# One Softplus call in place of Relu, Exp, Log and a maximum, in a selective scan kernel

### Which function is being tuned?

```python
def _mamba_block(u, ...):
    ...
    xc = silu(conv(xs) + conv_b)
    dbc = xc @ W_x
    dt, Bm, Cm = (dbc[..., :R], dbc[..., R:R + N], dbc[..., R + N:])
    delta = jax.nn.softplus(dt @ W_dt + b_dt)
    A = -jnp.exp(A_log)
    dA = jnp.exp(delta[..., None] * A)
    dBx = delta[..., None] * Bm[:, :, None, :] * xc[..., None]
    ...                      # h: scan over the tokens of h = dA * h + dBx
    y = jnp.einsum('blen,bln->ble', h, Cm) + Dp * xc
    y = y * jax.nn.silu(z)
    return y @ W_out
```

### Which lines change?

ScalarE's Softplus function reads the PSUM bank and writes `delta` at once. Its table set is loaded at slot 24, ahead of the first call, and the set with Exp and Log is loaded after the second call at slot 25 instead of after the second `tz`; each stage so has three table loads where it had two. VectorE's maximum is gone, and GpSimd's product stands at slot 27 instead of 28. The decays of slot 24 stand between the two Softplus calls and run with the Softplus set loaded.

```diff
                 DVE_AT = {("yg", 0): 4, ("yg", 1): 5, ("res", 0): 8, ("u", 0): 9, ("xc", 0): 19,
-                          ("xc", 1): 19, ("g", 0): 20, ("g", 1): 22, ("delta", 0): 26, ("delta", 1): 27}
+                          ("xc", 1): 19, ("g", 0): 20, ("g", 1): 22}
                 ACT_AT = {("sq", 0): 8, ("rms", 0): 9, ("xs", 0): 11, ("xs", 1): 11, ("weights", 0): 11, ("th", 0): 16,
-                          ("th", 1): 19, ("tz", 0): 21, ("tz", 1): 21, ("dbc", 0): 22, ("min", 0): 24, ("exp", 0): 24,
-                          ("min", 1): 24, ("log", 0): 24, ("exp", 1): 25, ("log", 1): 25, ("ct", 0): 29}
+                          ("th", 1): 19, ("tz", 0): 21, ("tz", 1): 21, ("dbc", 0): 22, ("sp", 0): 24, ("sp", 1): 25, ("ct", 0): 29}
...
-                POOL_AT = {("floats", 0): 7, ("dx", 0): 28, ("dx", 1): 28}
+                POOL_AT = {("floats", 0): 7, ("dx", 0): 27, ("dx", 1): 27}
...
                                 act.activation(g[:, par, pair(p), :], bank("z", w, p), ACT.Tanh).then_inc(tz_done, 1)
-                                if p == PAIRS - 1:
-                                    act.preload_act_table_set("natural_log_exp_and_others")
...
-                            elif kind == "min":
-
+                            elif kind == "sp":
+
+                                if p == 0:
+                                    act.preload_act_table_set("softplus")
                                 act.wait_ge(dl_mm, n)
-                                act.activation(delta[:, par, pair(p), :], bank("dl", w, p), ACT.Relu, scale=-1.0,
-                                               bias=eps[:, 2:3]).then_inc(p_min, 1)
-                            elif kind == "exp":
-                                act.wait_ge(p_min, n)
-                                act.activation(delta[:, par, pair(p), :], delta[:, par, pair(p), :], ACT.Exp, scale=-1.0,
-                                               bias=eps[:, 2:3]).then_inc(p_exp, 1)
-                            elif kind == "log":
-                                act.wait_ge(p_exp, n)
-                                act.activation(delta[:, par, pair(p), :], delta[:, par, pair(p), :], ACT.Ln,
-                                               bias=1.0).then_inc(p_log, 1)
+                                act.activation(delta[:, par, pair(p), :], bank("dl", w, p), ACT.Softplus).then_inc(delta_done, 1)
+                                if p == PAIRS - 1:
+                                    act.preload_act_table_set("natural_log_exp_and_others")
...
-                            elif kind == "delta":
-                                dve.wait_ge(p_log, n)
-                                dve.tensor_tensor(flat(delta[:, par, pair(p), :]), flat(delta[:, par, pair(p), :]),
-                                                  flat(bank("dl", w, p)), ALU.max).then_inc(delta_done, 1)
```

More of the change, by code:

```diff
@@ L33, in build @@
     EPS, EPS_MLSTM, FFN_SCALE = 1e-5, 1e-6, 1.0 / 127.0
-    SOFTPLUS_MAX = 16.0
     DBC = R + 2 * N
@@ L56, in build @@
         ident = sb(top, "ident", [P, P])
-        eps = sb(top, "eps", [P, 3])
+        eps = sb(top, "eps", [P, 2])
         v1 = sb(top, "v1", [P, LC, NH, DH + 1])
@@ L137, in _ @@
                         pool.memset(eps[:, 1:2], EPS_MLSTM).then_inc(const_set, 1)
-                        pool.memset(eps[:, 2:3], SOFTPLUS_MAX).then_inc(const_set, 1)
                         pool.memset(mean_mat[:], 1.0 / D)
@@ L279, in build @@
                 b_spread = [sem(f"b_spread_{k}") for k in range(B_GROUPS)]
-                dl_mm, p_min, p_exp, p_log, delta_done, dx_done = (
-                    sem("dl_mm"), sem("p_min"), sem("p_exp"), sem("p_log"), sem("delta_done"), sem("dx_done"))
+                dl_mm, delta_done, dx_done = sem("dl_mm"), sem("delta_done"), sem("dx_done")
                 ct_mm, ct_done = sem("ct_mm"), sem("ct_done")
```

### What does the profiler show before the change?

How to read it: one execution, slowest core, us unless ns; L and a number is a source line. 1 busy time by engine, 2 the same in 40 slices (tenths; PEclk the granted TensorE clock), 3 DMA queues, 4 the chain that set the end, 5 groups by cost and what they waited for, 6 DMA issues and landing times. The chain is left out here.

```text
span 935.6 us, 12018 instructions; the slowest of 8 cores (931.5 to 935.6 us)
## 1 busy us (share of the span) xinstructions
PE 725.8 (78%) x3644; PEld 572.6 (61%) x3644; DVE 758.7 (81%) x1161; ACT 590.0 (63%) x1283; POOL 640.7 (68%) x309
## 2 busy tenths in 40 slices
PE   0849878779787787787897887887887966577968
PEld 0637667577675676675776766766767755453435
DVE  4149979979999899799898998998997989955542
ACT  3268847758677588477686776884785765613220
POOL 3069888689886987986988769878867978720000
PEclk9978789799799798897996987988969967576779
DMA  7030300300203002003002020020030030000000
GB/s 163 0 103 1 102 1 1 103 1 9 95 1 88 14 1 102 1 1 102 2 12 90 1 89 14 1 92 1 0 91 1 4 88 0 1 29 0 1 0 22
DMA packets 19330, 33.47 MB, mean 36 GB/s; under 512 B 7362, under 2 KB 12802, under 8 KB 19268
## 3 DMA queue, kind: packets, MB, share of 16 engines
q1 hardware_dynamic: 17392, 32.67, 11.9%
q10 hardware_dynamic: 1876, 0.05, 0.1%
HBM read 31.99 MB, written 0.72 MB: 35 GB/s over the span
## 5 line engine op out<-in xcount | busy, mean ns | idle before, releaser
L679 POOL TENSOR_TENSOR hb<-dx,b_all 128x1024 f32<-128x1024 f32 x192 | 448.4, 2361 | 12.7 <-ACT state L479 9.3
L471 ACT ACTIVATE da<-delta,neg_a 128x256 f32<-128x256 f32 (+1 forms) x768 | 329.8, 466 | 141.4 <-DVE hb L746 86.2
L584 PE MATMUL ht<-ident,hb 128*128 128x128 f32 x1536 | 262.3, 318 | 75.1 <-DVE hb L746 37.9
L584 PEld LDWEIGHTS ht<-ident,hb 128*128 128x128 f32 x1536 | 214.8, 165 | 113.6 <-DVE hb L746 52.0
L741 DVE TENSOR_TENSOR_SCAN hb<-da,hb 128x512 f32<-128x512 f32 x192 | 229.1, 1214 | 4.4 <-POOL hb L679 4.3
L694 POOL TENSOR_TENSOR acc_p<-acc_p,scaled 128x1024 f32<-128x1024 f32 x60 | 141.5, 2358 | 48.8 <-ACT scaled L495 48.8
L761 DVE SCALAR_TENSOR_TENSOR acc<-ht,c_tok,acc 128x512 f32<-128x512 f32 x216 | 157.4, 730 | 0.4 <-PE ht L584 0.2
L745 DVE TENSOR_TENSOR_SCAN hb<-da,state,hb 128x256 f32<-128x256 f32 x192 | 142.1, 740 | 0.0
L746 DVE TENSOR_TENSOR_SCAN hb<-da,state,hb 128x256 f32<-128x256 f32 x192 | 139.7, 727 | 0.0
L534 PE MATMUL fr<-sq,w_in 128*128 128x256 f32 x384 | 95.6, 394 | 25.6 <-DVE xc L724 15.0
L667 POOL TENSOR_TENSOR dx<-delta,xc 128x512 f32<-128x512 f32 x24 | 30.5, 1270 | 109.1 <-DVE delta L732 109.1
(11 more groups left out here) (159 smaller groups left out, 760.9 us busy)
## 6 DMA issues: line engine op xcount, KB each, us to landing
b_all<-b_dram SPq DMA_DIRECT2D x48, 512.0 KB, 7.3
w_in<-in_L_attn_W_in SPq DMA_DIRECT2D x1, 1024.0 KB, 8.4
w_int<-in_L_ffn_w_gate SPq DMA_DIRECT2D x3, 256.0 KB, 8.7
w_int<-in_L_ffn_w_up SPq DMA_DIRECT2D x3, 256.0 KB, 8.1
w_int<-in_L_ffn_w_down SPq DMA_DIRECT2D x3, 256.0 KB, 7.6
x_nat<-in_x SPq DMA_DIRECT2D x1, 512.0 KB, 3.6
w_out<-in_L_attn_W_out SPq DMA_DIRECT2D x1, 512.0 KB, 11.7
v<-in_ctx SPq DMA_DIRECT2D x4, 128.0 KB, 9.3
```

The source lines that it names most:

```text
L471: last = act.activation(da[:, at % DA, t0, t:], delta[:, s % 2, c, t:], ACT.Exp, scale=neg_a[:, c, n:n + 1])
L584: last = pe.transpose(ht[:, (JB * m + j) % HT, c * P:(c + 1) * P], hb[:, m % HB, c, j * P:(j + 1) * P], ident[:])
L679: pool.tensor_tensor(hb[:, m % HB], dx[:, s % 2], b_all[:, s % 2, m % N, :].unsqueeze(1).broadcast_to([P, EC, T]), ALU.mult).then_inc(dbx_ ...
```

### How fast was the old version?

| | before |
|---|---|
| time, median of 3 runs | 965.95 us (954.15 to 966.46) |
| span of the profiled execution | 935.6 us on its slowest core (others from 931.5) |
| PE busy | 725.8 us, 78% |
| VectorE (DVE) busy | 758.7 us, 81% |
| ScalarE (ACT) busy | 590.0 us, 63% |
| GpSimd (POOL) busy | 640.7 us, 68% |
| 62 us windows within the stages, mean busy of 62 | DVE 56, POOL 51, PE 50, ACT 44 |

### Did it help?

The edit saved 3.7% of the run time.

| | before | after |
|---|---|---|
| device time, median | 960.32 us (954.15 to 966.46, 5 runs) | 925.77 us (924.15 to 946.73, 5 runs) |
| ratio to before, 95% interval | | 0.963 (0.953 to 0.974) |
| span of the profiled execution, slowest core | 935.6 us | 923.9 us |
| VectorE busy | 758.7 us | 743.5 us |
| ScalarE busy | 590.0 us | 606.6 us |

The kernel is faster by 35 us, but the profiled executions differ by only 12 us. Both are right. The device time is that of the slowest core, and in many executions some cores had a lower mean granted TensorE clock than the others and took longer. A number for the work alone is the median span of those cores whose mean clock was 0.85 or more; the bound is my choice. Over all device-timed executions of this study whose cores are on record it is 933.5 us before (26 core records) and 919.9 us after (60): a gain of 13.6 us.

What follows compares the result with a forecast made beforehand. The prediction took VectorE to bound the kernel in the scan stages, busy about 56 of every 62 us. Its terms summed as 966 - 16 - 12 - 2 = 936 us, with a range of 922 to 951 us.

Steps and rivals of the forecast that it cites:

- VectorE's 24 maxima: VectorE's maximum on the step size, in the scan stages: 24 instructions of 0.67 us removed, 16 us gained.
- one further table load: ScalarE, each stage: the change adds a table load of 1.28 us along with two Softplus calls.
- a ScalarE 1.4 us lighter per stage: ScalarE, each stage: six functions of 4.0 us go, two Softplus calls and a load come; about 1.4 us lighter.
- The estimate for Softplus itself: ScalarE's Softplus call, shown in no profile row: 0.6 to 0.7 us, like the Relu from the same bank.
- GpSimd's product start some 3 us earlier: GpSimd's product of step size and input: starts some 3 us earlier with Exp, Log and maximum gone.
- VectorE's 31.7 us wait for transposes at the stage's end: VectorE idle for TensorE's transposes, 31.7 us in 16 waits: 1.0 us a stage expected back, 12 us in all.
- 2 us to the start: Ahead of the first scan: about 2 us gained, once.
- The forecast's way to a slower kernel: ScalarE's decays late behind loads and Softplus: 46 us lost against 16 won, 996 us; slower by over 2%, chance 0.03.
- three buffers of decays: ScalarE's decays: three buffers of slack were said to speak against scans waiting out the loads and Softplus calls.

### Why was the prediction right in its direction and range, and wrong in its steps?

Here a span is the median time from first to last instruction over the cores whose mean granted TensorE clock was 0.85 or more. Decays are ScalarE's `da`, and they are late when VectorE's scans wait for them. The join is where TensorE adds GpSimd's sum of a stage, and `yg` VectorE's product with the gate behind it.

The measured gain, 960.32 to 925.77 us, has two parts. The main cause of the first is that delta is done without VectorE's maximum ahead of GpSimd's product: with only that maximum left out of the kernel before, the span fell from 933.5 to 916.0 us. Softplus with both calls side by side gave 22 us more (893.6), but as written its two calls stand apart with two unseen table loads, which took 26 us back, and so the changed kernel's span is 919.9 us, 13.6 under the kernel before. The second part, some 21 us in the time of the slowest core, goes with fewer cores at a lower clock (12 of 72 core records below 0.85, against 86 of 112 before); why there are fewer was not isolated, and when both kernels were timed again side by side the whole difference was 20.9 us (959.31 and 938.4), not 35.

Time, range and direction came out (936 us forecast, 922 to 951; 925.77 us measured), but this was partly luck. The terms added up to 30 us, at equal clock the change won 13.6, and the rest came from the cores' clock, to which the forecast gave no term.

- **The forecast gave VectorE's 24 maxima their full 16 us, since that engine sets the pace.** This step failed for its reason: leaving them out of the kernel before was worth 17.5 us, near the forecast's 16, but mostly since GpSimd's second product and the join behind it came earlier (12.9 of the 18.8 us that ten stages of one core won). With the maxima put back into the changed kernel, and nobody waiting for their result, the span was 920.0 us against 919.9. A high busy share (56 of 62 us) did not make VectorE the limit at that point: the loop runs from delta through GpSimd's products and sums to TensorE's join. With the two Softplus calls side by side, three loads a stage instead of five, the same instructions cost 10.3 us.
- **The forecast counted one further table load and a ScalarE 1.4 us lighter per stage.** This step failed: there were three further loads, of 1.28 us each, and ScalarE became 17 us busier in all (590.0 to 606.6). Exp decays stand between the two Softplus calls, and each change of function brought its own load. With the calls side by side, and so two loads fewer, the span fell from 919.9 to 893.6 us: the unseen pair cost 26 us, together with the decays that stood between the calls. The Trainium skill's page "ScalarE: Activation LUTs", in "Table sets: the hidden batching unit", says to do all calls of one set before those of the next; the run with the calls side by side agrees, and the trace has 1283 ns for each of the 22 loads that it saved. The estimate for Softplus itself, 0.6 to 0.7 us, was right at 0.60.
- **The forecast had GpSimd's product start some 3 us earlier.** For the first half of delta it did: 4.14 us after the step size's first matmul instead of 7.07, in the other kind of stage 3.97 instead of 6.40. But the second half, on which all later work of GpSimd waits, came at 8.84 instead of 9.61 us in one kind of stage and at the same 8.8 in the other. The step looked at the first of two products; the second one rules.
- **The forecast took 12 of VectorE's 31.7 us wait for transposes at the stage's end.** The forecast's way to it was an earlier sum on GpSimd and so an earlier join, and this step failed in the main. The wait did go to zero, but the join was no earlier in one kind of stage and 0.5 to 0.8 us earlier in the other, 3.3 us over ten stages. With the maximum put back ahead of GpSimd's product, beside Softplus and its five loads, the join was no earlier at all, and the wait was still only 4.9 us. Nor was it a net gain of 31.7 us, since VectorE now waits 33.6 us for late decays in the middle of the stage. Most of what ten stages won, 8.2 of 11.6 us, lies between the join and `yg`: in that same run the span was 6.5 us under the kernel before, 927.0 against 933.5, and TensorE mostly passed the join without falling to its lower clock.
- **The forecast gave 2 us to the start.** The first scan began at 59.60 instead of 60.58 us in the two profiles, 1.0 us, on different cores. Between the cores of one execution that start differs by up to 3.5 us, so the term can be neither confirmed nor refuted.
- **The forecast's way to a slower kernel, late decays behind the loads, at 996 us.** It was real, and the belief that three buffers of decays would cover it was wrong in part: 33.6 us of VectorE's waits are just this. It was outweighed, not absent.

Why TensorE enters the join at full clock in the changed kernel can be read from the traces, though no run isolates it. The late decays hold up the scans and with them TensorE's transposes, so that the matmuls of the skip term start 17.2 and 17.9 us into the two kinds of stage instead of 14.8 and 16.3, and end close to the join; TensorE's wait there falls from 33.7 to 8.5 us in all. The clock is not the whole story of that stretch: with both Softplus calls side by side the join came at 1.00 in nine of ten stages of core 1 and the way to `yg` still took 4.5 to 5.4 us.

### What carries over to other kernels?

Count table loads in the trace or in the compiled program, not in the source: a call of another set between two calls of a new one brings a pair of loads, and moving one step by one slot of ScalarE's order was worth 26 us here, twice what the whole change won at equal clock. When an engine is busy 90% of the time, ask which wait closes the loop before its instructions are given their full price; the test is to put the instructions back with nobody waiting for them. And when a product is made in halves, follow the last half.

### What did the runs show of the hardware?

**TensorE can come out of a wait at half its clock, which costs time beyond the wait itself.** In the kernel before, after an idle time of 2.98 us, the `acc_p` matmuls ran at a granted clock of 0.50, 9 in 2 us; after 1.86 us, at 1.00, 18 in 2 us. The idle time is not what decides, as another stage of the same core ran them at 1.00 after 3.83 us. From the join to `yg` the stages at 0.50 took 5.4 to 6.4 us before; those at 1.00 took 4.1 to 4.7 before and after.

**Cores lose their clock in pairs, and how often differed by kernel.** Cores 0 and 1, 2 and 3, 4 and 5, 6 and 7 had mean clocks within 0.016 of each other in every execution on record. Four cores of the kernel with both Softplus calls in one slot, in one execution:

```profile
core 0: 896.0 us, clock 0.874
core 1: 892.0 us, clock 0.881
core 2: 917.7 us, clock 0.783
core 3: 918.5 us, clock 0.781
```

The same 16 us on core 1 and then on core 2 (window, length, busy us and instructions of PE, PEld, DVE, ACT and POOL, then granted clock, DMA share and GB/s):

```profile
388.00:404.00 16.00, 13.00 (x74) 10.32 (x72) 14.24 (x24) 9.94 (x22) 13.98 (x6) 1.00 0.03 9
```

```profile
388.00:404.00 16.00, 16.00 (x80) 13.53 (x79) 15.75 (x25) 11.62 (x27) 14.68 (x7) 0.81 0.00 2
```

On core 2 TensorE, granted 0.81, was busy for the whole 16.00 us. The two cores are not at quite the same instructions there, but from `yg` to the next stage's step size core 2 took 39.2 and 38.5 us in most stages of the two kinds, where core 1 took 38.1 and 35.6 in all. The Trainium skill's page "TensorE: Matmul & The Clock Gate", in "Seeing it yourself", tells of a current limiter that takes a whole die to 13/16 of the clock when three of its cores run dense matmuls. The value agrees with the 0.81 here; that it takes the whole die does not, as cores 0 and 1 of the same die had 0.87 and 0.88 on the mean and core 1 had 1.00 in this stretch.

The number of core records with a mean clock below 0.85, by the kernel's table loads in a stage ("side by side": no decay between the two Softplus calls; "off the chain": the maximum computed with nobody waiting for its result; "in the chain": GpSimd's product waits for it):

| kernel | loads a stage | span at 0.85 or more | records below 0.85 | timed median |
|---|---|---|---|---|
| before | 2 | 933.5 us | 86 of 112 | 960.3 and 959.3 us |
| before without maximum | 2 | 916.0 us | 32 of 48 | 934.8 us |
| Softplus side by side | 3 | 893.6 us | 19 of 32 | 921.2 us |
| the same, maximum off the chain | 3 | 903.9 us | 19 of 40 | 928.0 us |
| changed | 5 | 919.9 us | 12 of 72 | 925.8 and 938.4 us |
| changed, maximum off the chain | 5 | 920.0 us | 5 of 32 | 926.4 us |
| changed, maximum in the chain | 5 | 927.0 us | 10 of 32 | 950.8 us |

A core below 0.80 took 957 us before and 942 us after, some 23 us more than its peers. The kernels with five loads have the fewest such cores, which is why the changed kernel's device time fell by 35 us in the first series when its span fell by 14, and why removing two loads brought 26 us in the span but 17 us in the device time. The counts are small, since cores come in pairs and each variant ran four to six times, and they are from more than one chip. On the one chip that timed five of these kernels side by side the order is the same: 38 of 56 before, 19 of 32 with the calls side by side, 8, 5 and 10 of 32 for the three kernels with five loads. That the pause of TensorE in the middle of each stage, which the late decays cause, is what keeps the clock up fits this table; no run tested it alone, and it stays open.

**A table load costs its own 1.28 us and little more.** In the profile of the changed kernel, the function behind a load starts 0.01 to 0.02 us after the load's end (419.23 + 1.28, then 420.53), and the load behind a function starts 0.01 us after it (420.53 + 0.60, then 421.14). The Trainium skill's page "ScalarE: Activation LUTs", in "What ACT_TABLE_LOAD costs", gives 1283 ns for the load, which this trace shows too, and some 1380 ns of drain with it, 2.66 us for a switch; here no such gap is seen, and the measured 1.3 us decides.
